# Routed experts on lists of the tokens that picked them, in a layer norm, mixture of experts and attention kernel

## What was changed

The two shared experts still run on all tokens. For each routed expert the tokens that picked it are put in a list, padded to whole blocks of 512; there are at most 2 x 4096 / 512 + 7 = 23 blocks (`ROUTED`), and always 23 are run.

- Prologue: the gains are applied to the tokens; only the shared first matrices are split. VectorE counts each expert's tokens and works out a list place for each of a token's two picks (`slot`) and the expert of each block (`expert`). SP fills the list area in DRAM with zeros.
- Experts, shared part: 8 units of 8 steps. `down` now has the hidden tile as weights and the second matrix streamed, so that its result has tokens on partitions: four products of 128 columns in place of one of 512. Meanwhile GpSimd scatters the tokens' rows to the lists, 64 indirect DMAs of 128 rows of 512 bytes.
- Experts, routed part: 23 units of 4 steps. SP loads a block's rows, its expert's matrices and biases (by an expert number read from SBUF), TensorE turns the rows, ScalarE and VectorE split rows and first matrix; the answer is stored in DRAM.
- Attention: for each batch GpSimd gathers both answers of each token with 16 indirect DMAs; VectorE adds them with their gates in slots 8 to 23 of the batch's first item, ScalarE takes tanh in slot 28, GpSimd makes silu and x + lepe * silu of the batch. The copies of x and of the weights, the q copy and the load of `rest` go. The k and q rounds move to slots 3, 5, 9 and 11 of the item before theirs. All loops are unrolled.

The diff, cut:

```diff
+            rows = ZERO // C
+            blank = io["slots"].rearrange("(g p r) c -> g p (r c)", p=P, r=rows)
+            for g in range(ROUTED * CH // (P * rows)):
+                sp.dma_start(blank[g, :, :], zero[:, :]).then_inc(zero_st, 16)
...
+            step(nc.vector.tensor_tensor_scan(running[:, :, :].rearrange("p e t -> p (e t)"),
+                                              of_tile[:, :, :].rearrange("p e t -> p (e t)"),
+                                              zero[:, 0:TILES * ER], 0.0, ALU.add, ALU.add))
...
+            for k in range(TOPK):
+                step(nc.vector.tensor_tensor(part[:, :, :], slot[:, :, :], pick[k][:, :, :], ALU.mult))
+                step(nc.vector.reduce_sum(slot_f[k][:, :], part[:, :, :], axis=AX.X))
+                step(nc.vector.tensor_copy(keep["slot"][:, k, :], slot_f[k][:, :]))
...
 def experts(nc, keep, ffn, io, psum):
+    SHARED = NCH
+    UNITS = SHARED + ROUTED
+    LAG = 2
...
+        def next_at(u, q):
+            return SHARED - 1 <= u < UNITS - 1 and q == (of(u) - 1 if u < SHARED else of(u) - 3)
...
+            def load(k):
+                i, e = k % SPARE, e_now[k % 2]
+                if k >= SPARE:
+                    sp.wait_ge(x_lo_ok, k - SPARE + 1)
+                    sp.wait_ge(w_lo_ok, k - SPARE + 1)
+                sp.dma_start(w_raw[i][:, :], io["w1"][:, bass.ds(e + ES, 1), :].rearrange("p a n -> p (a n)"))\
+                  .then_inc(w1_in[i], 16)
+                sp.dma_start(x_tok[i][:, :, :], x_v[k, :, :, :]).then_inc(x_in[i], 16)
+                if k >= SPARE:
+                    sp.wait_ge(down_ok, hids_before(SHARED + k - SPARE + 1))
+                    sp.wait_ge(y_out, SHARED + k - SPARE + 1)
+                sp.dma_start(w_2[i][:, :], io["w2"][:, bass.ds(e + ES, 1), :].rearrange("p a n -> p (a n)"))\
+                  .then_inc(w2_in[i], 16)
+                sp.dma_start(b_1[i][:, :], io["b1"][:, bass.ds(e + ES, 1), :].rearrange("p a n -> p (a n)"))\
+                  .then_inc(w2_in[i], 16)
+                sp.dma_start(b_2[i][:, :], io["b2"][bass.ds(e + ES, 1), :].broadcast_to([P, C]))\
+                  .then_inc(w2_in[i], 16)
+            def store(k):
+                sp.wait_ge(y_out, SHARED + k + 1)
+                sp.dma_start(y_v[k, :, :, :], y_tok[k % SPARE][:, :, :]).then_inc(y_st[k % SPARE], 16)
+            sp.wait_ge(moved_in, 16 * TOPK * TILES)
+            for k in range(ROUTED):
+                load(k)
+                if k >= SPARE:
+                    store(k - SPARE)
+                if k + 2 < ROUTED:
+                    e_now[k % 2] = sp.value_load(keep["expert"][0:1, k + 2:k + 3], min_val=0, max_val=ER - 1)
...
+            for t in range(TILES):
+                for k in range(TOPK):
+                    nc.gpsimd.indirect_dma_start(out=io["slots"], out_offset=bass.IndirectOffsetOnAxis(
+                        ap=keep["slot"][:, k, t:t + 1], axis=0), in_=ffn["xr_all"][:, t, :], in_offset=None)\
+                      .then_inc(moved_in, 16)
...
-                nc.tensor.matmul(bank[:, :], ffn["w2"][:, e, m], hidden[q % HB][:, :], start=first, stop=last)\
-                  .then_inc(down_ok, 1)
+                for t in range(CT):
+                    last = nc.tensor.matmul(bank[:, t * P:(t + 1) * P], hidden[n % HB][:, t * P:(t + 1) * P], w2,
+                                            start=q == 0 and t == 0, stop=q == of(u) - 1, skip_group_check=True)
...
+                    up(u, q)
...
+                    if next_at(u, q):
+                        prepare(u + 1 - SHARED)
+                if i >= LAG:
+                    down(*order[i - LAG])
...
+                if q == LAG and u > 0:
+                    output(u - 1)
+                if next_at(u, q):
+                    split(u + 1 - SHARED)
...
-    AT_SHIFT1, AT_QKV, AT_K, AT_Q, AT_SHIFT0, AT_LAST_OUT = 23, (13, 17), (47, 51), (57, 61), 54, 7
+    AT_SHIFT1, AT_QKV, AT_K, AT_Q, AT_SHIFT0, AT_LAST_OUT = 23, (13, 17), (3, 5), (9, 11), 54, 7
+    GATHER_AT, ADD_AT, TANH_AT = 0, 8, 28
...
+            def gather(b):
+                if b > 0:
+                    pool.wait_ge(added, KT * TOPK * b)
+                for k in range(TOPK):
+                    for t in range(KT):
+                        nc.gpsimd.indirect_dma_start(out=picked[k][:, t, :], out_offset=None, in_=io["answers"],
+                                                     in_offset=bass.IndirectOffsetOnAxis(
+                                                         ap=keep["slot"][:, k, b * KT + t:b * KT + t + 1], axis=0))\
+                          .then_inc(picked_in, 16)
...
                 if m:
                     values(n + 1, 1 - par)
+                if batch_of(n) is not None:
+                    silu(batch_of(n))
+                if batch_of(n + 1) is not None:
+                    gather(batch_of(n + 1))
                 if a:
                     combine(n, par, 0, base)
```

More of the change, by code:

```diff
@@ L85, in prologue @@
         x_q = sb("x_q", [P, B, QT, C])
[L86 to L89, removed]
+        w1_in = sb("w1_in", [P, ES, HID])
+        gains = sb("gains", [P, 2])
         cent = sb("cent", [P, ER])
         rank = sb("rank", [P, TILES, ER])
+        before = sb("before", [P, P])
+        ones = sb("ones", [P, P])
+        steps = sb("steps", [P, BT])
+        places = sb("places", [P, ROUTED])
+        zero = sb("zero", [P, ZERO])
         st = sb("st", [P, QT, 6])
@@ L109, in prologue @@
         rtotal = sb("rtotal", [P, TILES])
-        gate = sb("gate", [P, TILES, ER])
-        gateT = sb("gateT", [P, 2, P])
+        of_tile = sb("of_tile", [P, ER, TILES])
+        running = sb("running", [P, ER, TILES])
+        upto = sb("upto", [P, ER])
+        count = sb("count", [P, ER])
+        over = sb("over", [P, ER, BT])
+        blocks = sb("blocks", [P, ER])
+        blocks_upto = sb("blocks_upto", [P, ER])
+        moved = sb("moved", [P, ER])
+        past = sb("past", [P, ROUTED, ER])
+        which = sb("which", [P, ROUTED])
+        slot = sb("slot", [P, TILES, ER])
+        slot_f = [sb(f"slot_f{i}", [P, TILES]) for i in range(TOPK)]
         tr_n = [psum[0], psum[1]]
@@ L170, in _ @@
[L170 to L177, removed]
+            sp.dma_start(w1_in[:, :, :], io["w1"][:, 0:ES, :]).then_inc(w1_ld, 16)
+            for dst, src in ((before, "before"), (ones, "ones"), (steps, "steps"), (places, "places")):
+                sp.dma_start(dst[:, :], io[src]).then_inc(count_in, 16)
@@ new lines, in _ @@
+            step(nc.vector.reduce_sum(which[:, :], past[:, :, :], axis=AX.X))
+            step(nc.vector.tensor_scalar(keep["expert"][:, :], which[:, :], float(ER - 1), None, ALU.min))
+            step(nc.vector.tensor_tensor(moved[:, :], blocks_upto[:, :], blocks[:, :], ALU.subtract))
+            step(nc.vector.scalar_tensor_tensor(moved[:, :], moved[:, :], float(CH), upto[:, :],
+                                                ALU.mult, ALU.subtract))
+            step(nc.vector.tensor_tensor(moved[:, :], moved[:, :], count[:, :], ALU.add))
@@ L452, in _ @@
[L452 to L456 removed]
+            x_v = io["slots"].rearrange("(k t p) c -> k p t c", p=P, t=CT)
+            y_v = io["answers"].rearrange("(k t p) c -> k p t c", p=P, t=CT)
+            e_now = [sp.value_load(keep["expert"][0:1, k:k + 1], min_val=0, max_val=ER - 1) for k in range(2)]
+            def load(k):
[15 more added lines that the diff above has]
+                  .then_inc(w2_in[i], 16)
@@ new lines, in _ @@
+            order = steps()
+            for i in range(len(order) + LAG):
+                if i < len(order):
+                    u, q = order[i]
+                    up(u, q)
+                    if u < SHARED and u % 2 == 0 and q == CONV_AT:
+                        v_product(u // 2)
+                    if batch_at(u, q, TURN_AT) is not None:
+                        turn(u // 2)
+                    if next_at(u, q):
+                        prepare(u + 1 - SHARED)
+                if i >= LAG:
+                    down(*order[i - LAG])
@@ L645, in attention @@
+            output(UNITS - 1)
+            dve.wait_ge(ready, 2 + SHARED)
 def attention(nc, keep, io, psum):
```

791 lines of the change are left out of this document (407 added, 384 removed).

## What the kernel has to compute

```
u   = xn                                             # [4, 1024, 128], float32
h   = gelu(rmsnorm(u) * g @ W1[e] + b1[e])           # 512 hidden units, exact gelu
y_e = h @ W2[e] + b2[e]
f   = u + y_shared0 + y_shared1 + sum over the top 2 of 8 of gate_e * y_e
gate_e = sigmoid(u @ centroids)_e / sum of all 8 sigmoids
s   = attention(u): 16 heads of 8 channels, elu+1 and rotary on q and k,
      softmax, plus a 3-tap convolution of v over the tokens (lepe)
x   = x + s * silu(f)
```

## Where the time went without the edit

| | us |
|---|---|
| median of 3 runs | 1495.59 (1494.63 to 1496.21) |
| profiled execution | 1497.12 |
| its span, first to last instruction | 1495.3 |

### One profiled run, no edit

How to read it: one execution, slowest core, us unless ns; L and a number is a source line. 1 busy time by engine, 2 the same in 40 slices (tenths; PEclk the granted TensorE clock), 3 DMA queues, 4 the chain that set the end, 5 groups by cost and what they waited for, 6 DMA issues and landing times.

```text
span 1495.3 us, 23800 instructions
## 1 busy us (share of the span) xinstructions
PE 1422.5 (95%) x6578; PEld 822.0 (55%) x6578; DVE 843.1 (56%) x1523; ACT 861.5 (58%) x1551; POOL 351.3 (23%) x435
## 2 busy tenths in 40 slices
PE   5699999999999994799999999999999999999998
PEld 4456566665666662455555555555555555555553
DVE  6421111112111113788887888888888888888881
ACT  5444444444444441067766766766766676676767
POOL 0022213122221215330330331232133033033000
PEclk9699999999999997599999999999999999999999
DMA  5111211112121110111011011101101101101100
GB/s 170 60 33 27 57 40 42 42 28 54 26 60 35 36 50 26 39 44 48 4 47 45 12 37 45 31 18 46 46 3 45 46 3 45 46 11 40 46 9 5
DMA packets 91416, 57.75 MB, mean 39 GB/s; under 512 B 38352, under 2 KB 85328, under 8 KB 90960
## 3 DMA queue, kind: packets, MB, share of 16 engines
q1 hardware_dynamic: 91344, 56.97, 15.2%
HBM read 29.04 MB, written 4.33 MB: 22 GB/s over the span
## 4 chain that ended last, share of the span: by engine, by line
PE 57%; DVE 2%; issue 1%; DMA 0%; ACT 0%; SPq 0%; ACTq 0%; POOLq 0%; POOL 0%; DVEq 0%
PE pa L1037 19%; PE pa L1049 17%; PE pa L1060 16%; PE pa L1083 2%; PE pa L1093 2%; PE pa L1088 1%; DVE neg_half L1184 1%; DVE feat L786 0%; ACT prob L1121 0%; PE pa L1077 0%; DVE w_cur L776 0%; DMA q_mask<-q_raw 0%; SPq L921 0%; DMA w_all<-in_wqkv 0%; SPq L932 0%
## 5 line engine op out<-in xcount | busy, mean ns | idle before, releaser
L1184 DVE TENSOR_REDUCE neg_half<-pa 128x1 f32<-128x512 f32 x1024 | 645.4, 684 | 128.7 <-PE pa L1060 115.6
L1121 ACT ACTIVATE prob<-pa 128x512 f32<-128x512 f32 x1024 | 545.1, 600 | 233.6 <-PE pa L1037 207.3
L1037 PE MATMUL pa<-q_sh,k_mask 128*128 128x512 f32 x1024 | 433.1, 428 | 5.3 <-ACT prob L1121 5.0
L1060 PE MATMUL pa<-k_raw,q_mask 128*128 128x512 f32 x1024 | 412.9, 409 | 0.5
L536 ACT ACTIVATE hidden<-ps,b 128x512 f32<-128x512 f32 x320 | 220.0, 688 | 278.4 <-PE ps L472 278.4
L1037 PEld LDWEIGHTS pa<-q_sh,k_mask 128*128 128x128 f32 x1024 | 191.4, 188 | 241.0 <-ACT prob L1121 189.0
L485 PE MATMUL ps<-hidden,w 128*128 128x512 f32 x640 | 322.9, 592 | 0.0
L1049 PE MATMUL pa<-prob,v_st 128*32 128x512 f32 x2048 | 272.7, 604 | 1.2 <-ACT prob L1121 0.7
L470 PE MATMUL ps<-xrh,w1h 128*128 (+1 forms) x320 | 245.8, 768 | 3.7 <-ACTq L521 3.7
L574 DVE SCALAR_TENSOR_TENSOR gated<-ps,b,gates 128x512 f32<-128x512 f32 x64 | 48.0, 751 | 315.8 <-PE ps L485 315.8
L1060 PEld LDWEIGHTS pa<-k_raw,q_mask 128*128 128x128 f32 x1024 | 196.4, 192 | 44.9 <-DVE neg_half L1184 17.6
(11 more groups left out here) (128 smaller groups left out, 776.7 us busy)
## 6 DMA issues: line engine op xcount, KB each, us to landing
gates<-gate_scratch SPq DMA_DIRECT2D x64, 256.0 KB, 4.5
k_mask<-k_raw SPq DMA_DIRECT2D x64, 128.0 KB, 2.5
q_sh<-q_raw SPq DMA_DIRECT2D x16, 512.0 KB, 3.1
q_mask<-q_raw SPq DMA_DIRECT2D x64, 96.0 KB
w<-in_w SPq DMA_DIRECT2D x1, 2560.0 KB, 9.8
w_in<-in_w SPq DMA_DIRECT2D x2, 1280.0 KB, 9.7
x_q<-in_x SPq DMA_DIRECT2D x4, 512.0 KB, 8.8
x_c<-in_x SPq DMA_DIRECT2D x8, 256.0 KB, 5.3
```

Of the source, the lines that this page charges most:

```text
L1037: nc.tensor.matmul(score_bank(n, par, s)[:, :], k_mask[par][:, j, kt * P:(kt + 1) * P], q_sh[par][:, qh * CH:(qh + 1) * CH], start=True, s ...
L1060: nc.tensor.matmul(m_ps[(k + par) % MB][:, :], q_mask[par][:, j, qt * P:(qt + 1) * P], k_raw[par][:, kh * CH:(kh + 1) * CH], start=True, s ...
L1121: nc.scalar.activation(prob[s // J % 2][:, j, :], score_bank(n, par, s)[:, :], ACT.Exp, scale=SCALE)\
L1184: nc.vector.tensor_reduce(out=neg_half[par][:, qt, j, kh:kh + 1], in_=m_ps[(k + par) % MB][:, :], axis=AX.X, op=ALU.max, negate=True)\
```

## Forecast, written ahead of the run

TensorE's instruction stream was taken to bound the experts, and after the change a loop through SP the routed part. Experts -129, prologue +2 and attention +13 gave -114: 1383 us, 1382 beside the median, range 1305 to 1450.

## On the chip

Run time went down by 9.8%.

The changed kernel takes 1348.5 us (median of 4 runs, 1347.7 to 1351.4) against 1495.8 us before: ratio 0.902, 95% interval 0.900 to 0.904, so 147 us less where 114 were forecast. Its profiled execution has a span of 1345.6 us.

The account below looks back on a forecast made before the run.

Parts of the forecast that it names:

- Cost of a step: Expert stage: 0.70 us for the first matrix plus 0.93 for the second, 1.63 us a step.
- An indirect DMA: GpSimd's scatters and gathers: 1.2 us each, between 0.43 and 1.8; 64 scatters take 77 us, hidden by the shared part.
- the sum of 1442: Whole kernel: 1442 us if nothing of a fixed 2.0 us per GpSimd-issued DMA overlapped.
- The loop: Routed experts: token load back to token load through SP, 11.7 us plus 0.4 for the clock, 12.1 a block.
- the 11 to 13 that were named as a sign of being right: Routed experts: blocks 11 to 13 us apart, TensorE waiting before each block's transposes for x_tok's DMA.
- Prologue: Stage before the experts: 5.7 us more routing against 3.5 less other work, +2; zero fill ends with the chain.
- Attention: Last stage: -1 copies, -10 back edges, +13 adds, +8 k and q rounds, +3 gathers; +13 us, from -12 to +55.
- the list of what would prove the step wrong: Attention: first score of items 4, 8, 12 waiting for shift rows behind a late combine, among the signs of error.
- TensorE's own pace: Routed experts: short landings and quicker issues let blocks come at 7.2 us, 1284 us in all; chance 0.10.
- Dear indirect DMAs: Gathers and scatter: 1.6 to 2.3 us each makes them late, 1400 to 1480 us, likeliest 1420; chance 0.13.
- the slower case: Scatter and gathers: an indirect DMA above 2.4 us loses all the gain; 1637 us at 3.5 us each; chance 0.05.
- VectorE shut out by GpSimd: Shared experts: the first convolve tap waits for the whole scatter, +49 us, 1431 us; chance 0.07.

Follow-up runs that it names:

- The scatter run: Each of the 64 scatters issued twice, the first to a tensor nobody reads, against the changed kernel: 1407.1 us in a single run, 59 more.
- opening the first alone: SyncE issues the next block's w_raw and x_tok before waiting for the output of block k-2, against the changed kernel: 1316.6 us, ratio 0.881.
- one moved step: The next block's transposes and splits go one step later, so output precedes the split, against the changed kernel: 1291.1 us, ratio 0.863.
- the two edits together: Tokens issued ahead of the output wait, added to the kernel with later splits, gathers behind combine and spread adds: 1265.1 us against 1275.4.

## Afterwards

### Why the prediction was right, and where it was off

The sign and the mechanism were right: TensorE stops being the bound in the routed part, and a loop through SyncE, with 20 waits for tokens, takes its place. The time, 1348.5, lies 33 us under the forecast of 1382, and inside 1305 to 1450. By stage, the experts came out 51 us under, prologue and attention together 15 over, so that the total lies as near as it does is in part luck. By its steps:

- **Cost of a step**, 1.63: measured 1.59 (69.81 to 71.40), the eight second-matrix records at 0.11 each for the 0.116 taken. The shared part came out at 111 for 119, 3 of it by the steps. The timeline of the changed kernel's TensorE:

```profile
69.81 0.48 PE L565 MATMUL ps<-xrh,w1h 128*128 128x512 f32 x1
...
70.59 1.05 PE L584 MATMUL ps<-w2s,hidden 128*128 128x128 f32 x8
71.40 0.48 PE L565 MATMUL ps<-xrh,w1h 128*128 128x512 f32 x1
```

- **An indirect DMA**, 1.2 between 0.43 and 1.8: 1.28. It waits for no landing (2.2 us). The fixed cost of about 2.0 us that the Trainium skill, "DMA: Bandwidth & Descriptors", in the section on the anatomy of a DMA issued by GpSimd, gives one DMA is near that landing, so the trace agrees with the page on one DMA. Successive ones overlap here, so the sum of 1442 falls. The scatter was hidden under the shared part, as forecast.
- **The loop**, 11.7 and 0.4 for the clock: 10.2 together, below the 11 to 13 that were named as a sign of being right. The step that was mis-sized is the landing of x_tok, 5.3 taken from the load of x_c and 4.1 measured; and it was put on top of SyncE's 3.35 us (measured 3.05) as a term of its own. The trace shows 7.1 for both together, for 8.65. The rest of the turn (0.66 + 0.69 + 0.75 + 0.68 and the hand-overs, 3.1) is as taken. The register read, 1.0, was 0.56 in SyncE's queue (1.25 us from the store's issue to w_raw's where it stands between them, 0.69 where it doesn't). The 0.4 for the clock wasn't needed: granted 0.93 over the routed part. From the third transposes (185.02) to the last (391.09) it is 206 us for the 242 of the prediction, from the first to the third 12 for 14, behind the last 16 for 20: 42 us in all, which is the whole of the miss and 9 more.
- **Prologue**, +2: +4.7. The routing chain was right (44.66 to 61.17, 16.5 us for 16.7), the zero fill hidden; the 3.5 us that I estimated for less work ahead of the tanh were 1.0 (it starts at 44.17 for 45.17).
- **Attention**, +13: +25. The gathers cost 13 us and not 3, 4.3 in each of three places. I had left 20 us for 16 of them; the trace leaves 682.8 (the first score due) less 4.3 (store, four issues of shift rows, their landing) less 1.1 (combine) less 660.1, so 17.3 us or 1.08 us each, and they take 1.25. The wait is the one named in the list of what would prove the step wrong; the clock behind it was not in the sum. The adds were about right (2.7 a batch for 3.3). Back edges gave 0.5 to 1.0 each and not 1.7. The spacing of the k and q rounds shows no more than 0.3 an item. Ahead of the first attn operation and behind the last one 2.5 and 3.2 us were added (94.3 for 91.8 and 6.9 for 3.7 us). The first is about the price of a batch's adds, and the first batch's stand there (473.8 to 491.9). The second is GpSimd's drain, behind which alone the engines leave the stage, and which was at nothing in the sum: the last store lands 1.8 us after its issue, as before, but the drain takes 5.80 us for 0.56. By line, before and after (ns; start):

```profile
L665 POOLq DRAIN  x1: 563/563/563, 1492.5 to 1492.5; - x1
L747 POOLq DRAIN  x1: 5799/5799/5799, 1339.6 to 1339.6; - x1
```

  Why it is so long, more than 200 us after the last gather, no run shows.

The rivals. TensorE's own pace (0.10) was not reached, though one digit away: the run with the output ahead of the split comes near it (7.41 and 1291 us, for 7.2 and 1284). Dear indirect DMAs (0.13 and 0.05): the price was 1.28 and not 1.6 or more, but the mechanism in attention set in already there. The scatter run shows what the slower case would have cost. VectorE shut out by GpSimd (0.07): with the scatter running, VectorE's first operation of convolve took 0.81 to 0.98 us, for 0.81 before, and the others 1.28 as before. By line, in the changed kernel:

```profile
L698 DVE TENSOR_SCALAR lepe<-v_pad,cols x4: 812/892/976, 71.2 to 155.0; 128x1024 f32<-128x1024 f32 x4
```

So the wait of 6.61 us behind GpSimd's memsets has no likeness behind indirect DMAs. The kernel with twice the scatters shows 0.84 to 1.03 us. By the rule of the Trainium skill, "SBUF — State Buffer", section "Who interferes with whom", the second of the two engines to come blocks fully; the row of the memsets agrees, the rows beside the indirect DMAs show no such block.

### What to carry to other kernels

Where a stage stops being bound by one engine, write out the loop from a load's issue back to itself through every in-order queue, and then look for the second loop that the first one covers: opening the first alone brought 32 us, opening both 57, and one moved step opened both (the two edits together bring 10 more). Don't add issues and landings of neighbouring transfers as if they were independent; bound them together from a row of the same pattern. A slack that is to hide work has to be counted back from the last instruction that needs it, with every issue and landing of the chain that is queued behind.

### What was new of the hardware

- GpSimd starts an indirect DMA of 128 rows of 512 bytes every 1.25 to 1.30 us, scatter or gather, without waiting for the one before (the scatters land in 2.2), and VectorE is hardly held up beside it (1.03 for 0.81 us at most).
- Reading a number from SBUF into a SyncE register took 0.56 us in its queue, about what a DMA issue takes (0.52).
- A 256 KB load landed 3.0 us after its issue with a store of the same size issued 2.7 us ahead of it, 4.1 with the store 1.6 us ahead and 4.4 with it right behind: issuing the load 1.1 us later in its turn moved its arrival by 0.3 us.
- A wait of 2.5 us of TensorE was followed by 5.1 us at a mean granted clock of 0.67; wait and clock together cost 4.3.
- GpSimd's drain at the end of attention took 5.80 us in the changed kernel and 0.56 in the kernel before, and made the stage 3.1 us longer; why is open.
